# One PSUM bank for the attention output, the projection two batches later, biases as rows of ones

**Trace summary.** One profiled execution on the slowest core, in us unless ns is written; L12 is line 12 of the kernel. 1 busy time (PEld: TensorE's weight loads), 2 busy tenths in 40 slices (PEclk: granted clock), 3 DMA queues, 4 the chain that ended last, 5 costly groups with the idle time before them and its releaser, 6 DMA issues.

```text
span 210.0 us, 4153 instructions
## 1 busy us (share of the span) xinstructions
PE 160.6 (76%) x1496; PEld 91.6 (44%) x1496; DVE 135.8 (65%) x317; ACT 107.3 (51%) x157; POOL 81.9 (39%) x104
## 2 busy tenths in 40 slices
PE   0730071687997987987997999878947999999983
PEld 0100031423443534544344445343414688878773
DVE  1269679729369588497596695694859396755302
ACT  2000004057997695886885987968960312323220
POOL 8005823736328047065064220350390756070000
PEclk9999999999999999999999999999995899999998
DMA  4876996000000000000000000000000000101101
GB/s 95 262 196 172 364 415 169 2 0 0 3 2 0 3 0 3 0 0 0 0 0 0 5 0 3 0 2 3 0 0 0 3 0 3 58 0 59 56 0 56
DMA packets 4559, 10.15 MB, mean 48 GB/s; under 512 B 826, under 2 KB 3090, under 8 KB 4432
## 3 DMA queue, kind: packets, MB, share of 16 engines
q1 hardware_dynamic: 4206, 9.89, 14.6%
q10 hardware_dynamic: 336, 0.05, 0.1%
HBM read 8.72 MB, written 1.22 MB: 47 GB/s over the span
## 4 chain that ended last, share of the span: by engine, by line
PE 41%; DVE 22%; issue 13%; ACT 9%; DMA 8%; POOL 4%; DVEq 1%; SPq 1%; ACTq 0%
PE ps_o L1196 10%; PE ps_s L1183 8%; PE ps_o L1073 6%; DMA xall<-in_x 5%; ACT pTs L541 4%; PE ps_x L999 4%; PE ps_x L1100 4%; PE ps_s L1058 3%; DVE qst L739 2%; DVE xT L700 2%; PE ps_x L1171 2%; POOL z2s L458 2%; DMA mbc<-mod_rows 2%; ACT sq L505 2%; DVE bst L641 2%
## 5 line engine op out<-in xcount | busy, mean ns | idle before, releaser
L541 ACT ACTIVATE pTs<-ps_s,escale 128x1024 f32<-128x1024 f32 x64 | 69.6, 1114 | 25.7 <-PE ps_s L1058 25.6
L1073 PE MATMUL ps_o<-pTs,v 128*32 128x256 f32 x512 | 41.4, 405 | 5.8 <-ACT pTs L541 5.6
L596 ACT ACTIVATE late<-ps_s 120x512 f32<-120x512 f32 (+1 forms) x20 | 11.9, 596 | 27.2 <-PE ps_s L1183 27.2
L383 POOL COPY v<-raw 128x288 f32<-128x288 f32 x8 | 4.5, 560 | 50.8 <-PE ps_o L1073 36.4
L1058 PE MATMUL ps_s<-qT,kT 32*128 32x256 f16 x256 | 23.4, 281 | 0.4 <-ACT pTs L541 0.4
L1196 PE MATMUL ps_o<-w_sb,late 120*128 120x144 f32 (+1 forms) x160 | 20.8, 287 | 0.7 <-ACT late L596 0.7
L1196 PEld LDWEIGHTS ps_o<-w_sb,late 120*128 120x128 f32 (+1 forms) x160 | 19.9, 190 | 1.2 <-ACT late L596 1.2
L1073 PEld LDWEIGHTS ps_o<-pTs,v 128*32 128x32 f32 x512 | 10.9, 110 | 20.2 <-issue 8.7
L1183 PE MATMUL ps_s<-late,w1s 110*120 110x512 f16 (+1 forms) x80 | 19.6, 399 | 0.0
L548 ACT ACTIVATE oT<-ps_o 128x256 f32<-128x256 f32 x32 | 12.3, 386 | 10.5 <-PE ps_o L1073 10.5
L705 DVE TENSOR_REDUCE ssum<-sq 128x64 f32<-128x576 f32 x8 | 6.0, 753 | 17.4 <-ACT sq L505 17.4
(11 more groups left out here) (110 smaller groups left out, 287.2 us busy)
## 6 DMA issues: line engine op xcount, KB each, us to landing
mbc<-mod_rows SPq DMA_DIRECT2D x8, 576.0 KB, 8.5
xall<-in_x SPq DMA_DIRECT2D x1, 1152.0 KB, 9.7
late<-in_w SPq DMA_DIRECT2D x1, 990.0 KB
out<-late SPq DMA_DIRECT2D x3, 288.0 KB, 2.2
z2s<-in_w_qkv SPq DMA_DIRECT2D x1, 742.5 KB
pTs<-in_w_mod SPq DMA_DIRECT2D x1, 486.0 KB
w_sb<-in_w SPq DMA_DIRECT2D x1, 337.5 KB
out<-late SPq DMA_DIRECT2D x2, 144.0 KB, 1.8
```

The source lines that it names most:

```text
L541: nc.scalar.activation(pT[u % NP].rearrange("p g n -> p (g n)"), ps_s[:, 2 * (u % 2):2 * (u % 2) + 2, :].rearrange("p a n -> p (a n)"), AC ...
L596: nc.scalar.activation(hT[k % 2][0:FW[f], f, :], ps_s[0:FW[f], (NF * k + f) % 4, :], ACT.Gelu_apprx_tanh, scale=UNSCALE).then_inc(gelued, 1)
L1073: mm = nc.tensor.matmul(ps_o[SLOT * g:SLOT * (g + 1), j % 2, 0:N], v[par][:, i, h, :], pT[u % NP][:, g, :], start=(i == 0), stop=(i == I - 1))
```

**Starting point.**

| | us |
|---|---|
| median of 3 runs | 212.95 |
| the three runs | 212.70, 212.95, 215.06 |
| the profiled execution, its own time | 212.15 |
| its span, first to last instruction | 210.0 |
| PE busy | 160.6 (76%) |
| DVE busy | 135.8 (65%) |
| ACT busy | 107.3 (51%) |
| POOL busy | 81.9 (39%) |

**Task.**

```python
mod = swish(c) @ w_mod + b_mod
sh_msa, sc_msa, g_msa, sh_mlp, sc_mlp, g_mlp = split(mod, 6, axis=1)
xn = _ln(x) * (1 + sc_msa[:, None, :]) + sh_msa[:, None, :]
q, k, v = heads(xn @ w_qkv + b_qkv)
q, k = _ln(q, g_q), _ln(k, g_k)
attn = softmax(einsum('bhqd,bhkd->bhqk', q, k) * HD ** (-0.5))
o = einsum('bhqk,bhkd->bhqd', attn, v)
x = x + g_msa[:, None, :] * (merge(o) @ w_proj + b_proj)
xn2 = _ln(x) * (1 + sc_mlp[:, None, :]) + sh_mlp[:, None, :]
x = x + g_mlp[:, None, :] * (gelu(xn2 @ w1 + b1) @ w2 + b2)
```

**Modification.** The attention output uses one bank of `ps_o`: two output groups lie side by side in bank 1, and ScalarE copies a pair of groups at once, twice a batch instead of four times; `values` of units 0 and 4 wait for the copy of the pair before. Bank 0 of `ps_o` is given to the transposed x and to the projection. The projection of batch n runs two iterations later instead of one, and with it `projected` and `residual`. The projection's bias and the second bias become a row of the weights against a row of ones in the left operand; `bias_in`, the bias rows of `mod_rows` and `mbc`, and GpSimd's L464 go. `residual` adds into `xall` in place, so `keep` and VectorE's copy L836 go. GpSimd standardises each half tile in one instruction with two scalars instead of two over the whole. On VectorE `stack` comes ahead of `sums`, `split_k` ahead of `normalise` (the division), `split_q` ahead of `channels` without `xT_out` between them, and `xT_out` after `q_out`. On TensorE `transpose_x` comes earlier, and `transpose_k` no longer waits for `xT_out`. The loops are written out.

```diff
-MODS = 8
-A1, A2, B1, B2, GA, GM, GAB, GMB = range(MODS)
+MODS = 6
+A1, A2, B1, B2, GA, GM = range(MODS)
...
+        x_bank = ps_o[:, 0, :].bitcast(F16).rearrange("p (c n) -> p c n", c=NC)
+        def proj_bank(n):
+            return ps_o[:, 0, :] if n < B - 2 else ps_x[:, 1, :]
...
+            sp.dma_start(wp_sb[HT:HT + 1, 0, :], b_proj.rearrange("(o c) -> o c", o=1)).then_inc(ld_w, 16)
-            sp.wait_ge(set_dve.sem, set_dve.after(0, "mGB"))
+            sp.wait_ge(set_dve.sem, set_dve.after(0, "mG"))
...
+            sp.wait_ge(ld_w, 48)
+            sp.dma_start(w2_sb[FW[-1]:FW[-1] + 1, NF - 1, :], b2.rearrange("(o c) -> o c", o=1)).then_inc(b2_row, 16)
...
 standardise (GpSimd)
+                if S is prep:
+                    for i in range(I):
+                        t = b * I + i
+                        nc.gpsimd.tensor_scalar(z[:, i, :], xall[:, b, i * H:(i + 1) * H], mv[:, t, 0:1], rstd[:, t:t + 1],
+                                                ALU.subtract, ALU.mult).then_inc(S.pool.sem, 1)
+                    return
...
-                nc.gpsimd.tensor_tensor(xb(b), xb(b), mb(b, GAB), ALU.add).then_inc(biased, 1)
-                nc.gpsimd.tensor_copy(xb(n), x1[:]).then_inc(kept, 1)
-                nc.gpsimd.tensor_tensor(xk, xk, m2(k, GMB), ALU.add).then_inc(res_pool, 1)
...
 iteration (ScalarE)
+            def output(n, pair, par):
+                act.wait_ge(summed, n * U + 4 * (pair + 1))
+                nc.scalar.activation(oT[par][:, 2 * pair:2 * pair + 2, :].rearrange("p j n -> p (j n)"), ps_o[:, 1, :],
+                                     ACT.Copy).then_inc(o_out, 1)
...
-                    output(n - 1, 3, 1 - par)
+                    output(n - 1, 1, 1 - par)
                 if makes:
                     roots(n + 1, prep)
                 exponentials(n, 1)
+                exponentials(n, 2)
+                exponentials(n, 3)
                 if not makes:
                     early_roots()
-                exponentials(n, 2)
+                exponentials(n, 4)
                 output(n, 0, par)
-                exponentials(n, 3)
-                exponentials(n, 4)
-                output(n, 1, par)
                 exponentials(n, 5)
                 exponentials(n, 6)
-                output(n, 2, par)
                 exponentials(n, 7)
...
+            nc.vector.memset(o_ch[64:HT + 1], 1.0).then_inc(o_ones, 1)
+            nc.vector.memset(hT[0][FW[-1]:FW[-1] + 1, NF - 1, :], 1.0).then_inc(h_ones, 1)
-            nc.vector.tensor_tensor(mrow[:, GAB:GAB + 2, :], m3[:, :, 2, :], bias2[:], ALU.mult).then_inc(D.sem, 1)
...
 residual (VectorE)
-                nc.vector.tensor_tensor(x1[:], xb(n), xt[:], ALU.add).then_inc(post_dve.sem, 1)
+                nc.vector.tensor_tensor(xb(n), xb(n), xt[:], ALU.add).then_inc(res_dve.sem, 1)
...
-                nc.vector.tensor_copy(bst[:, ds(n * I, I), :], bst2[:]).then_inc(post_dve.sem, 1)
...
 iteration (VectorE)
+                if ahead and not first:
+                    stack(n + 2, prep)
                 if makes:
                     sums(n + 1, prep)
-                if ahead:
+                if ahead and first:
                     stack(n + 2, prep)
+                if n >= 2:
+                    projected(n - 2)
                 if makes:
                     norm_qk(n + 1, prep)
+                if makes:
+                    split_k(n + 1, prep)
                 if not first:
                     normalise(n - 1)
                 if makes:
-                    split_k(n + 1, prep)
-                if makes:
                     split_q(n + 1, prep)
-                if ahead:
-                    xT_out(n + 2, prep)
                 if not first:
                     channels(n - 1)
                 if makes:
                     k_out(n + 1, prep, 1 - par)
                     q_out(n + 1, prep, 1 - par)
-                if not first:
-                    projected(n - 1)
-                    residual(n - 1)
+                if ahead:
+                    xT_out(n + 2, prep)
+                if n >= 2:
+                    residual(n - 2)
...
 the last iteration and the tail (VectorE)
+            projected(B - 3)
+            normalise(B - 2)
+            residual(B - 3)
             aggregate(early)
-            normalise(B - 2)
             dve.wait_ge(root_act.sem, root_act.after(0, "y0"))
             roots(0, early)
-            dve.wait_ge(kept, 2)
             standardise2(0)
             channels(B - 2)
...
             dve.wait_ge(w1_made, 2)
+            nc.vector.memset(hT[1][FW[-1]:FW[-1] + 1, NF - 1, :], 1.0).then_inc(h_ones, 1)
             zT_out(1)
...
 values (TensorE)
-                if i == 0 and (is_later(n) or j >= 2):
-                    pe.wait_ge(o_out, n * JG + (j - 1))
+                if u % 4 == 0 and n * 2 + u // 4 > 0:
+                    pe.wait_ge(o_out, n * 2 + u // 4)
...
+                    mm = nc.tensor.matmul(ps_o[SLOT * g:SLOT * (g + 1), 1, (j % 2) * N:(j % 2 + 1) * N], v[par][:, i, h, :],
...
 project (TensorE)
+                        k = HT + 1 - c
+                        mm = nc.tensor.matmul(proj_bank(n)[:, i * H:(i + 1) * H], o_ch[0:k, c, i * P:(i + 1) * P], wp_sb[0:k, c, :],
...
 iteration (TensorE)
                 scores(n, 1, par)
-                values(n, 0, par)
+                if n >= 2:
+                    project(n - 2)
                 scores(n, 2, par)
                 if makes:
                     qkv_used(n + 1, prep)
                 if not first:
                     transpose_o(n - 1, 1 - par)
+                values(n, 0, par)
+                if ahead:
+                    if n >= 2:
+                        pe.wait_ge(gated, n - 1)
+                    transpose_x(n + 2, prep)
                 values(n, 1, par)
                 scores(n, 3, par)
                 values(n, 2, par)
+                scores(n, 4, par)
                 if not first:
                     transpose_o_tok(n - 1)
-                if ahead:
-                    transpose_x(n + 2, prep)
-                scores(n, 4, par)
                 values(n, 3, par)
                 scores(n, 5, par)
                 if makes:
-                    if ahead:
-                        pe.wait_ge(prep.x.sem, prep.x.after(n + 2, "xT"))
...
                     transpose_k(n + 1, prep)
                 values(n, 4, par)
+                scores(n, 6, par)
...
                     transpose_q(n + 1, prep)
-                scores(n, 6, par)
-                if not first:
-                    if makes:
-                        pe.wait_ge(prep.dve.sem, prep.dve.after(n + 1, "kT"))
-                    project(n - 1)
                 values(n, 5, par)
                 scores(n, 7, par)
                 if makes:
                     scores(n + 1, 0, 1 - par)
+                values(n, 6, par)
                 if ahead:
-                    if not first:
-                        pe.wait_ge(gated, n)
                     pe.wait_ge(prep.dve.sem, prep.dve.after(n + 1, "qT"))
                     make_qkv(n + 2, prep)
-                values(n, 6, par)
...
 the last iteration (TensorE)
             values(n - 1, 7, 1 - par)
             scores(n, 1, par)
-            pe.wait_ge(gated, n - 1)
+            project(n - 2)
             values(n, 0, par)
```

More of the change, by code:

```diff
@@ L245, in build @@
         post_pe = Steps(sem("post_pe"), "otok och proj")
-        post_dve = Steps(sem("post_dve"), "rden o och x1 bn0 bn1 bs")
+        post_dve = Steps(sem("post_dve"), "rden o och")
+        res_dve = Steps(sem("res_dve"), "x1 bn0 bn1")
         gated = sem("gated")
-        kept = sem("kept")
+        b2_row = sem("b2_row")
+        o_ones = sem("o_ones")
+        h_ones = sem("h_ones")
         ln2_z = Steps(sem("ln2_z"), "z0 z1 z2 z3")
@@ L406, in _ @@
             gains(0, prep)
-            bias_in(0)
-            bias_in(1)
             pool.wait_ge(rest_stats.root.sem, rest_stats.root.after(0, "rstd"))
@@ L411, in _, with iteration @@
             modulate(2, prep)
-            bias_in(2)
-            def keep(n):
-                pool.wait_ge(post_dve.sem, post_dve.after(n, "x1"))
-                nc.gpsimd.tensor_copy(xb(n), x1[:]).then_inc(kept, 1)
-            def iteration(n, par, keeps=True, norms=True):
+            def iteration(n, par, norms=True):
                 v_slots(n + 1, 1 - par)
@@ L426, in iteration @@
                     modulate(n + 3, prep)
-                    bias_in(n + 3)
-                if keeps:
-                    keep(n - 2)
-            iteration(0, 0, keeps=False)
+            iteration(0, 0)
             for b in range(4, B):
                 pool.wait_ge(mod_bc[b], 16)
-            iteration(1, 1, keeps=False)
-            with pool.Fori(1, 2) as it:
+            iteration(1, 1)
+            for it in range(1, 2):
                 iteration(it * 2, 0)
@@ L443, in _ @@
             nc.gpsimd.tensor_scalar(w1_h, w1_f, WS, lo_row[:, 0:1], ALU.mult, ALU.mult).then_inc(w1_made, 1)
```

(37 more changed lines are left out.)

60 lines of the change are left out of this document (20 added, 40 removed).

**After the run.** The kernel now needs 4.3% less time.

The changed kernel took 204.64 us (median of 4 runs, 203.34 to 206.28); the kernel before, run beside it, 214.0 (212.7 to 215.37). The ratio is 0.957 with a 95% interval of 0.946 to 0.967. Ratios and their intervals leave out slow executions, some per cent longer whatever the kernel; medians and ranges are over all executions. The profiled execution took 204.19, with a span of 202.4 against 210.0.

A forecast was written before the change was run, and what follows sets the result against it. TensorE was the nearest floor, with a chain of waits through VectorE, slowed by GpSimd, adding the rest. Loop -5.8 and -0.2, setup -1.4, tail +1.5 sum to -5.9: 206.25 profiled, 207.0 median; own range 205 to 209.5, overall 202 to 211.

The forecast's parts named there:

- the short tail: Last iteration: idle before the z transposes shrinks, clock may not fall; 204.0 to 205.5, 203.7 by the skill's rule; chance 0.14.
- the ring: Loop, `sums` to `sums`: VectorE to the division's end 5.68, TensorE 6.8, then 0.81; 13.3 an iteration.
- TensorE's part: Loop, from the division's end through transposes, values, scores and qkv: 6.8 in all.
- the forecast's floor: Loop: TensorE's busy time, taken as 13.1 us an iteration, up to 13.4.
- the overlap that the forecast put at up to 0.3: Loop, TensorE: a batch's last `scores` and the next batch's first may no longer overlap, costing up to 0.3.
- The copy at `values` 0: Loop: the copy stands behind sq and raw, covered by project, a score and output transposes, over 2 us; cost zero.
- The bank rival: Loop: the single bank makes TensorE wait for copies at `values` 4 and 0; up to 218; chance 0.08.
- the forecast's signs of being wrong: TensorE waiting for the copy at `values` 0 or 4, k split over 1.1 us, or `standardise2` over 3 us later.
- z's two operations: Loop, GpSimd: each half-tile operation bounded by 0 and 0.88, taken as 0.44; meeting the q split off the ring, zero cost.
- The lock rival: Loop: k split waits for qg and both z halves, 0.7 more, 14.0 an iteration; +3.5 to 210.5; chance 0.15.
- Setup: Before the loop: 1.4 gained, 1.0 from q's split free of `bias_in` and 0.4 from z in halves.
- Tail: Last iteration: +2.6 for batch 5's work ahead of `standardise2`, -1.1 for the fp16 cast; net +1.5, ends 0 and +3.

The follow-up runs named there:

- dve_back: The changed kernel with VectorE's old order put back (division ahead of k's split), nothing else undone: median 204.94 us.
- gp_back: The changed kernel with GpSimd's old z restored and two operations as long as `bias_in` and `keep` writing into a spare tile: median 205.86 us.
- proj_back: The changed kernel with the projection back at its old place, one iteration later instead of two, after q's transposes: median 207.62 us.
- both_early: The changed kernel with batch 5's projection, residual and statistics at the end of iteration 6, and w1's preparation moved out of the tail: 198.6 us, ratio 0.926.
- b_z: The kernel before with only GpSimd's new z (two half-tile operations with two scalars): 210.13 us, ratio 0.980.
- tail_early: The changed kernel with batch 5's projection moved from the last iteration to the end of iteration 6: 202.45 us, ratio 0.939.
- w1_early: The changed kernel with w1's preparation out of the tail: GpSimd's product ahead of its iteration 4, VectorE's difference halved into iterations 4 and 5: 201.13 us, ratio 0.940.
- b_gp: The kernel before without GpSimd's `bias_in`, `keep` and its tail addition, residual adding in place, loops written out: 210.94 us, ratio 0.978.

**Why the prediction was right, and where its terms were off.**

- **The total: right in size, with luck in the sum.** The profiled execution was forecast at 206.25 and took 204.19. Against the forecast the loop came out 0.94 shorter, iteration 0 0.35 shorter, the tail 1.28 shorter and the setup 0.87 longer; together -1.7. That the setup's miss took back part of the others is luck. The median, 204.64, lies just under the forecast's own range of 205 to 209.5, inside that of the short tail, though the clock did fall.
- **Mechanism of the loop: right in the wait that goes, but the ring is not the limit.** k's transposes start behind scores 5, iteration 5 is no shorter than the others, the division ends 5.50 after `sums` (forecast 5.68), TensorE's part is 6.90 (6.8), the rest 0.72 (0.81). But dve_back, where the division stands ahead of k's split again, and gp_back take the same 13.12. So TensorE's stream sets the length, the forecast's floor, and the ring's 13.3 came near because the two are nearly level. 13.12 against 13.3 makes the loop 0.9 better over iterations 1 to 5: 7.29 - 0.35 (iteration 0) = 6.94 against 6.0. The k split beside qg grew by 0.13 (0.94 against 0.81); 0.12 was taken.
- **Floor: the right figure, partly for a wrong reason.** I read TensorE's 13.13 busy as its fixed work. proj_back does the same matmuls in 12.52 busy, and the 0.6 lies in the scores (2.37 busy there, 3.02 in the changed kernel, tile `ps_s`). Where the scores of two units stand side by side, eight matmuls take 0.40, as long as four alone (0.39). proj_back has two such pairs, scores 1 with 2 and 7 with the next 0. In the changed kernel `project` stands between scores 1 and 2, which the forecast did not count; the other pair takes 0.68, since its second weight load waits for `qT`'s copy, the overlap that the forecast put at up to 0.3. TensorE of proj_back at the end of iteration 3, then TensorE and its weight loads in iteration 3 of the changed kernel:

```profile
102.28 0.40 PE L1042 MATMUL ps_s<-qT,kT 32*128 32x256 f16 x8
```

```profile
94.33 0.68 PE L1045 MATMUL ps_s<-qT,kT 32*128 32x256 f16 x8
```

```profile
94.61 0.11 PEld L1045 LDWEIGHTS ps_s<-qT,kT 32*128 32x128 f16 x4 [0.17 <-DVE qT L745]
```

- **Single output bank: right in the loop, and the cover was the point.** The copy at `values` 0 was forecast as covered by project, a score and the output transposes. proj_back takes project out of that cover and TensorE waits 1.20. The bank rival's price was real; it was paid by the late projection, except in iteration 1 (1.20). In the last iteration the copy did hold TensorE, for 1.73, one of the forecast's signs of being wrong. The forecast also saw no repeating gap from too few banks in the rows of before; the 1.31 of the earlier trace rows is one, alike in iterations 2 and 4, since `xT` holds the bank that k's transposes need.
- **GpSimd: mis-sized, without effect here.** z's two operations were bounded by 0.88 each and taken as 0.44; they take 2.17 for the two. The lock rival (+3.5) did not happen, since z starts only behind qg, when the k split is nearly done, and VectorE's reciprocal, division and cast beside it take what they take alone (0.35, 0.46, 0.46), only the subtraction 0.64 instead of 0.50.
- **Setup: mis-sized, -0.53 against -1.4.** q's split free of `bias_in` gave 14.25 to 13.43 from the setup's `sums` to the next: -0.82 for the 1.0 taken. The 0.4 for z in halves is not there: `sums` came at 32.06 against 31.77, and over all runs at 31.40 to 32.06 with the new z and at 31.54 to 32.35 with the old one on the changed setup.
- **Tail: mis-sized, +0.22 against +1.5.** `standardise2` is later by 2.12 (2.6 taken), the fp16 cast shorter by 1.18 (1.1), so the z transposes are later by 0.92; from there to the end took 50.39 instead of 51.09 (158.91 to 210.0), 0.7 that I had no term for; its cause stays open.
- **Short tail rival: not in the changed kernel.** Its idle shrank from 4.52 to 2.88, but the clock had fallen before it, after the 1.73 at `values` 4. In both_early the idle is 0.64 and the clock stays at 1.00, as that rival had it. The 0.3 behind its 203.7 stands without working.

What stays open: whether an order of TensorE's steps with both pairs of scores side by side, and the gap at the output transposes still filled, could give the 0.6 back. No run tried it.

**What to carry to other kernels.**

When several parts of a change cut the same wait, one can look worthless when it is undone and like most of the gain when done alone (here GpSimd's work, 0 and 0.97 of 1.63): try both ways before naming the cause. Before a buffer is taken away, find the work that will stand in the gap, and move it there in the same change. Once the loop is level with its busiest engine, look at the tail for preparatory work that runs beside the critical step and slows it: here 2.55 of work moved into idle time shortened the tail by 3.2.

**What the runs showed of the hardware.**

- **Which GpSimd operation runs beside it decides how long VectorE is held up, and TENSOR_SCALAR is not always the mild one.** Beside z as TENSOR_TENSOR, VectorE's q split takes 0.92 and 0.97; beside z as TENSOR_SCALAR 0.47 and 0.64, with GpSimd itself slower. But GpSimd's product for w1 is a TENSOR_SCALAR too, 110x2304 with fp16 output, and beside it L748 of the same b_z takes 2.28, and the cast of the changed kernel 1.70. Whether length or output makes the difference, no run shows. VectorE of b_z; GpSimd and VectorE of the changed kernel:

```profile
135.64 2.28 DVE L748 TENSOR_TENSOR qst<-qg,qst 128x288 f16<-128x288 f32 x1
```

```profile
128.51 2.38 POOL L439 TENSOR_SCALAR late<-late,lo_row 110x2304 f16<-110x2304 f32 x1
```

```profile
129.52 1.70 DVE L728 CAST qst<-qg 128x576 f16<-128x576 f32 x1
```

  The Trainium skill's "SBUF — State Buffer", section "Who interferes with whom", lets a VectorE operation with two SBUF inputs contend with any GpSimd operation that reads SBUF; L748 of b_z has two such inputs, and here its price runs from 0.64 to 2.28.
- **The loser was the one that was recorded first.** L453 was recorded 0.43 before w1's operation, took 4.24 and, without it, 1.40; VectorE took 2.55 beside GpSimd and 2 x 1.34 in halves alone. The same section of the Trainium skill says that issue order decides who blocks. At this place, in the kernel before, the changed kernel and tail_early alike, the one recorded first was the one held up; GpSimd's recorded spans are rough.
- **TensorE can run at its lower pace while the granted clock shows 1.00.** In iteration 0, gp_back's matmuls of `values` take 1.08 and dve_back's 0.64 at the same point. The timelines of TensorE, first gp_back, then dve_back, and the window of gp_back:

```profile
49.38 1.08 PE L1080 MATMUL ps_o<-pTs,v 128*32 128x256 f32 x8
```

```profile
49.01 0.64 PE L1058 MATMUL ps_o<-pTs,v 128*32 128x256 f32 x8
```

```profile
48.70:54.70 6.00, 6.00 (x52) 1.90 (x48) 3.31 (x5) 3.78 (x4) 4.60 (x6) 1.00 0.01 3
```

  and the same stretch of dve_back, with 80 matmuls where gp_back has 52:

```profile
48.70:54.70 6.00, 5.61 (x80) 2.37 (x80) 3.71 (x6) 5.11 (x6) 4.26 (x5) 1.00 0.01 3
```

  The pace rose at 48.7 in dve_back and at 58.5 in gp_back. Iteration 0 took 12.53 in the one and 15.87 in the other: 3.34 of the 3.8 by which their spans differ (200.7 and 204.5). Over all profiled executions it lay between 12.53 and 15.98.
- **The length of a wait doesn't tell by itself whether the clock falls.** In w1_early the longest wait ahead of the fall was 1.73 (until 143.70); the clock was 0.70 in 144 to 148 and 0.50 in 148 to 152. The changed kernel has the same 1.73, until 144.31, and 0.55 in 146 to 148. In both_early, with nothing above 0.64 there, it stayed at 1.00. In b_gp k's transposes wait 1.31 to 1.33 in iterations 1 to 4. The clock fell behind this wait in iteration 2 alone, where matmuls then ran at 0.50, the lower level, for about 6 us:

```profile
81.00:85.00 4.00, 3.88 (x32) 2.52 (x33) 1.97 (x3) 1.24 (x2) 0.04 (x1) 0.61 0.00 0
85.00:88.00 3.00, 3.00 (x23) 1.41 (x22) 1.58 (x5) 0.72 (x3) 0.00 (x0) 0.50 0.00 0
```
